# Folding a per-feature scale and bias into the next layer's weights in an eight-core MoE block kernel

## Chip, cores and metric

The kernel runs on all 8 cores of one Trainium2 chip. Each core takes one of the 8 sequences (8192 tokens of 1024 features) and computes the whole block for it; the cores exchange nothing. The metric is device microseconds of the slowest core.

## What is computed

From the reference, cut to what matters here (`xn` is the input normalised over its features; I = 2048, D = 1024, a grouped convolution with 4 taps and 8 groups, 8 experts of 512 with the best 2 chosen, and a shared expert of 1024):

```python
p = xn @ in_proj_w.T                       # 1024 -> 4096
h, gate = p[..., :I], silu(p[..., I:])
h = (conv(h) + conv_b) * gate              # grouped, causal, 4 taps
residual = h
hn = (h - mean(h)) * rsqrt(var(h) + eps) * ln_g + ln_b   # second layernorm, over 2048
m = silu(hn @ fc_w.T + fc_b) @ cproj_w.T + cproj_b       # 2048 -> 1024 -> 2048
attn = (m + residual) @ out_w.T
x = x + attn + moe(xn) + shared(xn)
```

The change concerns the line `hn` and the product with `fc_w` behind it. In the setup `ln_g` is all ones, `ln_b` and `fc_b` are all zeros; the kernel reads them as data all the same.

## The kernel before, in words

A core works through 16 tiles of 512 tokens (`for i in range(n_tiles)`, L389). Within a tile, features lie on the 128 partitions and tokens along the free dimension, so a 2048-feature tensor is 16 chunks `c` of 128x512. Every product is a run of 128x128 by 128x512 matmuls issued by one helper, `mm_job` (L213; all of them show as L221), into a PSUM bank given by `next_bank`.

All weights are cut into 54 images, "slots", of 128x4096 (1 MB in bf16), listed in `slot_order`. They pass through a ring of 6 buffers in SBUF, slot s in buffer s mod 6, once per tile. `load_slot` (L227) does it: in tile 0 GpSimd issues a DMA that reads the fp32 image and casts it to bf16 (L232), and SyncE then writes the bf16 slot back to a scratch in HBM, `wsc` (L237); in tiles 1 to 15 SyncE loads the slot from `wsc` (L244). Each slot holds 32 blocks of 128x128, so it serves 32 matmuls of a tile; the fc weights are slots 16 to 19, the cp weights slots 20 to 23.

The order on each engine is the order in which the code calls `p.add`. `Plan` finds from the declared regions which earlier operation each one must wait for, and turns that into semaphore waits; each engine carries out its own operations strictly in the order written. A DMA queue has four semaphores used in turn, so the fifth DMA waits until the first has landed.

Stages of a tile, as far as the change goes:

1. `ip`: 256 matmuls, ScalarE copies h to `hpre` (L400) and silu(gate) to `gate` (L407).
2. `cv`: the convolution from `hpre`; VectorE makes `hbuf` (L456); ScalarE squares it (L419); TensorE sums both over partitions with a column of ones (L425, L431) for the layernorm statistics.
3. Statistics on one partition (L498 to L519), then TensorE spreads the two rows over 128 partitions, into PSUM columns 0:512 (L535, 1/std) and 512:1024 (L539, -mean/std).
4. Between statistics and fc, as work for TensorE meanwhile: gate and up products of experts 0 and 1, g0, u0, g1, u1, 32 matmuls each; g0 stands ahead of L535, the other 96 matmuls behind L539. ScalarE empties each result (L531, L551, L560, L570).
5. Normalising, L573 to L594: for each of the 16 chunks VectorE does `tmp = hbuf * PS[0:512]` (L576) and `tmp = tmp + PS[512:1024]` (L582), and ScalarE does `hpre = tmp * ln_g + ln_b` into bf16 (L588). `tmp` has two halves, chunk c uses half c mod 2.
6. `fc`: 8 output blocks of 16 matmuls over `hpre`; ScalarE applies silu with the bias `fc_b` (L605).
7. `cp` (VectorE adds the residual, L622), `ow`, then experts, shared expert and output.

Of the kernel before, what the change touches and what calls it, by code (L numbers as in the profile page):

```python
# [42 lines left out]
SLOT = {k: idx for idx, k in enumerate(SLOT_ORDER)}  # L43
# [98 lines left out]
def build_nc(n_tiles):  # L142
    T = n_tiles * TT
    p = Plan()
    nc = bass.Bass("TRN2", target_bir_lowering=False)

    x_h = nc.dram_tensor("x", [T, D], F32, kind="ExternalInput").ap()
    wimg_h = nc.dram_tensor("wimg", [NSLOT, 128, SLOTC], F32, kind="ExternalInput").ap()
# [10 lines left out]
    hpre = e(nc.sbuf_tensor("hpre", [128, KI * W], BF16))  # L159
# [26 lines left out]
    qln1 = e(nc.sbuf_tensor("qln1", [128, 4], F32))  # L186
    vsc = e(nc.sbuf_tensor("vsc", [128, 8], F32))
    consts = e(nc.sbuf_tensor("consts", [128, 4], F32))
    PS = e(nc.psum_tensor("PS", [128, 3072], F32))
    PT = e(nc.psum_tensor("PT", [128, 2048], BF16))  # L190

# [11 lines left out]
    def R(t, lo, hi):  # L203
        return (t, lo, hi)
# [3 lines left out]
    def next_bank():  # L208
        b = rot["banks"][rot["i"] % len(rot["banks"])]
        rot["i"] += 1  # L210
        return b
# [12 lines left out]
    def slot_base(s):  # L224
        return (s % RING) * SLOTC
# [23 lines left out]
    def slot_ap(key, lo, hi):  # L249
        b = slot_base(SLOT[key])  # L250
        return (ring[:, b + lo:b + hi], R("ring", b + lo, b + hi))
# [11 lines left out]
    def scr_reg(base, oc):  # L263
# [4 lines left out]
          writes=[R("cvec_sb", 0, 80)], dma="q_sync")  # L268
    p.add("gpsimd", lambda: nc.gpsimd.dma_start(wrsb[:, :], wr_h),
          writes=[R("wrsb", 0, 64)], dma="q_gp")  # L270
    p.add("gpsimd", lambda: nc.gpsimd.memset(ones[:, :], 1.0),
          writes=[R("ones_sb", 0, 2)])
    p.add("gpsimd", lambda: nc.gpsimd.memset(onesrow[:, :], 1.0),
          writes=[R("onesrow", 0, 128)])
    p.add("gpsimd", lambda: nc.gpsimd.memset(consts[:, 0:1], 1e-5),
          writes=[R("consts", 0, 1)])
    p.add("gpsimd", lambda: nc.gpsimd.memset(consts[:, 1:2], -0.5),
          writes=[R("consts", 1, 2)])
    p.add("gpsimd", lambda: nc.gpsimd.memset(consts[:, 2:3], -1.0),
          writes=[R("consts", 2, 3)])  # L280
    p.add("gpsimd", lambda: nc.gpsimd.iota(tmp[:, 0:128], [[0, 128]],
          channel_multiplier=1, allow_small_or_imprecise_dtypes=True),
          writes=[R("tmp", 0, 128)])
    p.add("gpsimd", lambda: nc.gpsimd.iota(tmp[:, 512:640], [[1, 128]],
          channel_multiplier=0, allow_small_or_imprecise_dtypes=True),
          writes=[R("tmp", 512, 640)])
    p.add("vector", lambda: nc.vector.tensor_tensor(
        iden[:, :], tmp[:, 0:128], tmp[:, 512:640], ALU.is_equal),
        reads=[R("tmp", 0, 128), R("tmp", 512, 640)], writes=[R("iden", 0, 128)])
    p.add("vector", lambda: nc.vector.tensor_tensor(  # L290
        iden32[:, :], tmp[:, 0:128], tmp[:, 512:640], ALU.is_equal),
        reads=[R("tmp", 0, 128), R("tmp", 512, 640)], writes=[R("iden32", 0, 128)])
    p.add("gpsimd", lambda: nc.gpsimd.iota(tmp[0:8, 0:1024], [[1, 8], [0, 128]],
          channel_multiplier=0, allow_small_or_imprecise_dtypes=True),
          writes=[R("tmp", 0, 1024)])
    p.add("gpsimd", lambda: nc.gpsimd.iota(yacc[0:8, 0:1024], [[0, 8], [0, 128]],
          channel_multiplier=1, allow_small_or_imprecise_dtypes=True),
          writes=[R("yacc", 0, 1024)])
    p.add("vector", lambda: nc.vector.tensor_tensor(
        eh[:, :], tmp[0:8, 0:1024], yacc[0:8, 0:1024], ALU.is_equal),  # L300
        reads=[R("tmp", 0, 1024), R("yacc", 0, 1024)], writes=[R("eh", 0, 1024)])
# [87 lines left out]
    for i in range(n_tiles):  # L389
# [183 lines left out]
        for c in range(KI):  # L573
            s2 = c % 2
            p.add("vector",
                  (lambda c=c, s2=s2: nc.vector.tensor_tensor(  # L576
                      tmp[:, s2 * 512:(s2 + 1) * 512], hbuf[:, c * TT:(c + 1) * TT],
                      PS[:, 0:512], ALU.mult)),
                  reads=[R("hbuf", c * TT, (c + 1) * TT), R("PS", 0, 512)],
                  writes=[R("tmp", s2 * 512, (s2 + 1) * 512)])  # L580
            p.add("vector",
                  (lambda s2=s2: nc.vector.tensor_tensor(  # L582
                      tmp[:, s2 * 512:(s2 + 1) * 512],
                      tmp[:, s2 * 512:(s2 + 1) * 512], PS[:, 512:1024], ALU.add)),
                  reads=[R("tmp", s2 * 512, (s2 + 1) * 512), R("PS", 512, 1024)],
                  writes=[R("tmp", s2 * 512, (s2 + 1) * 512)])
            p.add("scalar",
                  (lambda c=c, s2=s2: nc.scalar.activation(  # L588
                      hpre[:, c * W + 3: c * W + 3 + TT],
                      tmp[:, s2 * 512:(s2 + 1) * 512], AF.Identity,  # L590
                      bias=cvec[:, 32 + c:33 + c], scale=cvec[:, 16 + c:17 + c])),
                  reads=[R("tmp", s2 * 512, (s2 + 1) * 512),
                         R("cvec_sb", 16 + c, 17 + c), R("cvec_sb", 32 + c, 33 + c)],
                  writes=[R("hpre", c * W + 3, c * W + 3 + TT)])  # L594

        hn_rhs = [(hpre[:, c * W + 3: c * W + 3 + TT],
                   R("hpre", c * W + 3, c * W + 3 + TT)) for c in range(KI)]
        for oc in range(8):
            if oc % 2 == 0:
                load_slot(i, ("fc", oc // 2))  # L600
            lo = next_bank()
            mm_job(wslot(("fc", oc // 2), KI, 256, oc % 2), hn_rhs, lo,
                   tag=f"fc{oc}")
            p.add("scalar",
                  (lambda oc=oc, lo=lo: nc.scalar.activation(  # L605
                      tfc[:, oc * TT:(oc + 1) * TT], PS[:, lo:lo + TT], AF.Silu,
                      bias=cvec[:, 48 + oc:49 + oc])),
                  reads=[R("PS", lo, lo + TT), R("cvec_sb", 48 + oc, 49 + oc)],
                  writes=[R("tfc", oc * TT, (oc + 1) * TT)])

        rot["banks"] = [1024, 1536, 2048, 2560, 512]
# [389 lines left out]
```

How the kernel before makes its waits and increments, by code:

```python
            def emit_stream(en):  # L884
                eng_obj = getattr(nc, en)
                for op in per_engine[en]:
                    for sem_name, val in op["waits"]:
                        eng_obj.wait_ge(sems[sem_name], val)
                    inst = op["emit"]()
                    if op["dma"] is not None:
                        inst.then_inc(sems[op["dma"]], 16)
                    elif op["inc"]:
                        inst.then_inc(sems["e_" + en], 1)
# [13 lines left out]
            @block.sync  # L907
            def _(sy):
                emit_stream("sync")
                for ln in range(NLANE):
                    sy.wait_ge(sems[f"q_sync{ln}"], counts.get(f"q_sync{ln}", 0))
# [1 line left out]
            @block.gpsimd  # L913
            def _(g):
                emit_stream("gpsimd")
                for ln in range(NLANE):
                    g.wait_ge(sems[f"q_gp{ln}"], counts.get(f"q_gp{ln}", 0))
```

## Time and profile before

| what | value |
|---|---|
| median of the 3 runs shown | 7802.6 us (6995.66 to 8048.67) |
| the profiled execution, its own time | 6996.16 us |
| its span, slowest core (7) | 6994.6 us |
| spans of the 8 cores | 6986.5 to 6994.6 us |
| TensorE busy | 6499.4 us, 93% |
| VectorE busy | 2340.3 us, 33% |
| ScalarE busy | 1863.5 us, 27% |
| GpSimd busy | 44.1 us, 1% |
| length of a tile, 1 to 15 | about 428 us |

Rows give times in microseconds, with durations of one instruction in nanoseconds in the grouped views. "Idle before, releaser" is how long the engine stood idle ahead of an instruction and what ended it. Matmuls are pipelined: one lasts 0.38 us in the records, but the next starts 0.216 us after it.

### The profile page before, as it was taken

The page shows a single profiled execution, that of the slowest core. Times are in us where ns is not written, and L with a number is a line of the kernel's source. Part 1 is how long each engine was busy: PE and PEld are TensorE (multiplying, and loading weights), DVE is VectorE, ACT ScalarE, POOL GpSimd, SP SyncE. Part 2 cuts the span into 40 slices and gives each one's busy share as a digit, 9 for nine tenths or more (in the row PEclk, how much of TensorE's full clock was granted, in tenths as well). Part 3 has the DMA queues.
Part 4 walks back from the last instruction along what each step waited for, and adds up shares of the span by engine and source line. Part 5 has one row for each costly group of instructions (what it writes and reads, how often), then busy time and mean ns, then how long its engine had stood idle before and what let it go on. Part 6 is the DMA issues. An engine that isn't in the chain of part 4 may idle for free.

```text
span 6994.6 us, 83950 instructions; the slowest of 8 cores (6986.5 to 6994.6 us)
## 1 busy us (share of the span) xinstructions
PE 6499.4 (93%) x29600; PEld 2820.0 (40%) x29600; DVE 2340.3 (33%) x3858; ACT 1863.5 (27%) x2946; POOL 44.1 (1%) x85
## 2 busy tenths in 40 slices
PE   7778998999989999899998999999998998999988
PEld 3333443434434344343443434444343443434434
DVE  1232333423334242332423334233342333423234
ACT  3213223232232322323232232322323223232221
POOL 0000000000000000000000000000000000000000
PEclk9999999999999999999999999999999999999999
DMA  9995334433434344344443434433433433434433
GB/s 205 223 214 188 136 139 148 145 139 145 150 133 145 141 146 160 121 146 143 145 157 127 145 142 143 154 127 139 151 145 139 145 142 141 144 141 144 150 121 115
DMA packets 149780, 1035.19 MB, mean 148 GB/s; under 512 B 15488, under 2 KB 15488, under 8 KB 31872
## 3 DMA queue, kind: packets, MB, share of 16 engines
q1 hardware_dynamic: 133008, 939.62, 37.5%
q0 software_dynamic: 16368, 90.20, 6.8%
q8 instruction: 251, 4.11, 0.2%
q14 instruction: 153, 1.25, 0.1%
HBM read 996.22 MB, written 90.18 MB: 155 GB/s over the span
## 4 chain that ended last, share of the span: by engine, by line
PE 82%; DMA 7%; DVE 5%; issue 3%; ACT 2%; another core or an unknown queue 0%; DVEq 0%; ACTq 0%; SPq 0%; POOL 0%; POOLq 0%
PE PS L221 79%; DMA ring<-wimg 5%; DVE tmp L576 2%; DMA wsc<-ring 2%; PE PS L425 1%; DVE tmp L582 1%; PE PS L431 1%; ACT xnf L380 0%; PE PS L771 0%; DVE xtok L857 0%; ACT hpre L588 0%; DVE scr L717 0%; PE PT L366 0%; ACT L509 0%; ACT L531 0%
## 5 line engine op out<-in xcount | busy, mean ns | idle before, releaser
L221 PE MATMUL PS<-xnf,ring 128*128 128x512 bf16 x14336 | 3168.4, 383 | 44.7 <-DMA ring<-wimg 32.3
L221 PEld LDWEIGHTS PS<-xnf,ring 128*128 128x128 bf16 x14336 | 1403.0, 99 | 1774.3 <-issue 142.9
L221 PE MATMUL PS<-hpre,ring 128*128 128x512 bf16 x4096 | 1042.4, 400 | 225.2 <-ACT hpre L588 219.4
L221 PE MATMUL PS<-scr,ring 128*128 128x512 bf16 x5120 | 1139.8, 382 | 27.2 <-DMA ring<-wimg 18.9
L737 DVE TENSOR_TENSOR yacc<-yacc,PS 128x512 f32<-128x512 f32 x1024 | 691.2, 687 | 1241.1 <-PE PS L221 1240.2
L221 PEld LDWEIGHTS PS<-scr,ring 128*128 128x128 bf16 x5120 | 500.6, 98 | 641.1 <-issue 55.9
L221 PEld LDWEIGHTS PS<-hpre,ring 128*128 128x128 bf16 x4096 | 390.3, 100 | 860.3 <-issue 472.8
L756 ACT ACTIVATE scr<-PS 128x512 bf16<-128x512 f32 x384 | 228.8, 597 | 1023.2 <-PE PS L221 1006.8
L221 PE MATMUL PS<-tfc,ring 128*128 128x512 bf16 x2048 | 448.4, 381 | 8.9 <-DMA ring<-wimg 8.9
L221 PE MATMUL PS<-gate,ring 128*128 128x512 bf16 x2048 | 445.1, 379 | 8.5 <-DMA ring<-wimg 8.5
L622 DVE SCALAR_TENSOR_TENSOR gate<-PS,cvec_sb,hbuf 128x512 bf16<-128x512 f32 x256 | 192.3, 751 | 724.1 <-PE PS L221 724.1
L857 DVE TENSOR_TENSOR xtok<-xtok,PT 128x1024 f32<-128x1024 f32 x64 | 73.9, 1216 | 831.4 <-PE PT L848 831.2
L767 ACT CAST scr<-PS 128x512 bf16<-128x512 f32 x384 | 224.8, 585 | 447.2 <-PE PS L221 447.2
L456 DVE SCALAR_TENSOR_TENSOR hbuf<-PS,cvec_sb,gate 128x512 bf16<-128x512 f32 x256 | 192.3, 751 | 434.3 <-PE PS L221 432.2
L221 PEld LDWEIGHTS PS<-tfc,ring 128*128 128x128 bf16 x2048 | 200.8, 98 | 254.1 <-issue 15.2
L221 PEld LDWEIGHTS PS<-gate,ring 128*128 128x128 bf16 x2048 | 200.2, 98 | 251.0 <-issue 10.3
L576 DVE TENSOR_TENSOR tmp<-hbuf,PS 128x512 f32<-128x512 bf16 x256 | 174.5, 682 | 346.4 <-ACT hpre L588 322.9
L419 ACT ACTIVATE sqscr<-hbuf 128x512 bf16<-128x512 bf16 x256 | 161.2, 630 | 476.2 <-DVE hbuf L456 450.6
L588 ACT ACTIVATE hpre<-tmp,cvec_sb 128x512 bf16<-128x512 f32 x256 | 206.8, 814 | 135.3 <-DVE tmp L582 135.3
L781 DVE TENSOR_TENSOR scr<-scr,PS 128x512 bf16<-128x512 bf16 x384 | 237.5, 681 | 0.0
L407 ACT ACTIVATE gate<-PS 128x512 bf16<-128x512 f32 x256 | 152.7, 597 | 293.5 <-PE PS L221 293.5
L400 ACT CAST hpre<-PS 128x512 bf16<-128x512 f32 x256 | 150.2, 587 | 287.1 <-PE PS L221 287.1
(96 smaller groups left out, 2153.8 us busy)
## 6 DMA issues: line engine op xcount, KB each, us to landing
ring<-wsc SPq DMA_DIRECT2D x810, 1024.0 KB, 5.0
ring<-wimg POOLq DMA_DIRECT2D x54, 1024.0 KB, 31.2
wsc<-ring SPq DMA_DIRECT2D x54, 1024.0 KB, 26.6
xtok<-x SPq DMA_DIRECT2D x16, 2048.0 KB, 10.4
y<-xtok POOLq DMA_DIRECT2D x16, 2048.0 KB, 7.4
cvec_sb<-cvec SPq DMA_DIRECT2D x1, 40.0 KB, 2.0
wrsb<-wrimg POOLq DMA_DIRECT2D x1, 16.0 KB, 10.1
```

Source lines behind the costliest of these rows:

```text
L221: nc.tensor.matmul(PS[0:mh, lo:lo + TT], la, ra, start=st, stop=sp)),
L400: (lambda oc=oc, lo=lo: nc.scalar.copy(hpre[:, oc * W + 3: oc * W + 3 + TT], PS[:, lo:lo + TT])),
L407: (lambda g=g, lo=lo: nc.scalar.activation(gate[:, g * TT:(g + 1) * TT], PS[:, lo:lo + TT], AF.Silu)),
L419: (lambda c=c, sq=sq: nc.scalar.activation(sqscr[:, sq * TT:(sq + 1) * TT], hbuf[:, c * TT:(c + 1) * TT], AF.Square)),
L456: (lambda oc=oc, lo=lo: nc.vector.scalar_tensor_tensor(hbuf[:, oc * TT:(oc + 1) * TT], PS[:, lo:lo + TT], cvec[:, oc:oc + 1], gate[:, oc * ...
L576: (lambda c=c, s2=s2: nc.vector.tensor_tensor(tmp[:, s2 * 512:(s2 + 1) * 512], hbuf[:, c * TT:(c + 1) * TT], PS[:, 0:512], ALU.mult)),
L588: (lambda c=c, s2=s2: nc.scalar.activation(hpre[:, c * W + 3: c * W + 3 + TT], tmp[:, s2 * 512:(s2 + 1) * 512], AF.Identity, bias=cvec[:, ...
L622: (lambda oc=oc, lo=lo: nc.vector.scalar_tensor_tensor(gate[:, oc * TT:(oc + 1) * TT], PS[:, lo:lo + TT], cvec[:, 56 + oc:57 + oc], hbuf[: ...
L737: (lambda oc=oc, lo=lo: nc.vector.tensor_tensor(yacc[:, oc * TT:(oc + 1) * TT], yacc[:, oc * TT:(oc + 1) * TT], PS[:, lo:lo + TT], ALU.add)),
L756: (lambda dst=dst, lo=lo: nc.scalar.activation(dst, PS[:, lo:lo + TT], AF.Silu)),
L767: (lambda dst=dst, lo=lo: nc.scalar.copy(dst, PS[:, lo:lo + TT])),
L781: nc.vector.tensor_tensor(ha, sa, PS[:, 0:512], ALU.mult)),
```

## The change

The scale `ln_g` is moved out of the activations and into the fc weights, and `ln_b` into a bias. VectorE's second operation (now L584) writes `hpre` directly, and ScalarE's L588 is gone in all tiles. In tile 0 alone, ahead of the fc matmuls, the four fc slots are loaded one after the other (L598); of each slot, TensorE first multiplies the unscaled weights by `ln_b` as a one-column moving operand (L611, 128 matmuls in all), VectorE adds `fc_b` to give `fbias` (L617), then scales the slot in the ring in 16 pieces of 128x256 by `ln_g` (L626), and SyncE writes the scaled slot to `wsc` (L634). Later tiles load the scaled slots as before. The silu reads `fbias` in place of `fc_b`.

```diff
             p.add("vector",
-                  (lambda s2=s2: nc.vector.tensor_tensor(
-                      tmp[:, s2 * 512:(s2 + 1) * 512],
+                  (lambda c=c, s2=s2: nc.vector.tensor_tensor(
+                      hpre[:, c * W + 3: c * W + 3 + TT],
                       tmp[:, s2 * 512:(s2 + 1) * 512], PS[:, 512:1024], ALU.add)),
...
-            p.add("scalar",
-                  (lambda c=c, s2=s2: nc.scalar.activation(
-                      hpre[:, c * W + 3: c * W + 3 + TT],
-                      tmp[:, s2 * 512:(s2 + 1) * 512], AF.Identity,
-                      bias=cvec[:, 32 + c:33 + c], scale=cvec[:, 16 + c:17 + c])),
...
+        if i == 0:
+            p.add("vector", lambda: nc.vector.tensor_copy(
+                lnbbf[:, :], cvec[:, 32:48]),
...
+            for j in range(4):
+                sidx = SLOT[("fc", j)]
+                bb = slot_base(sidx)
+                p.add("gpsimd",
+                      (lambda sidx=sidx, bb=bb: nc.gpsimd.dma_start(
+                          ring[:, bb:bb + SLOTC], wimg_h[sidx])),
...
+                for jj2 in range(2):
...
+                    for c in range(KI):
...
+                               nc.tensor.matmul(PS[0:128, lo:lo + 1], la,
+                                                lnbbf[:, c:c + 1],
+                                                start=(c == 0), stop=(c == KI - 1))),
...
+                          (lambda oc2=oc2, lo=lo: nc.vector.scalar_tensor_tensor(
+                              fbias[:, oc2:oc2 + 1], PS[0:128, lo:lo + 1], 1.0,
+                              cvec[:, 48 + oc2:49 + oc2], ALU.mult, ALU.add)),
...
+                for c in range(KI):
...
+                          (lambda j=j, c=c, lo2=lo2: nc.vector.tensor_scalar_mul(
+                              slot_ap(("fc", j), lo2, lo2 + 256)[0],
+                              slot_ap(("fc", j), lo2, lo2 + 256)[0],
+                              cvec[:, 16 + c:17 + c])),
...
+                p.add("sync",
+                      (lambda sidx=sidx, bb=bb: nc.sync.dma_start(
+                          wsc_h[sidx], ring[:, bb:bb + SLOTC])),
...
-            if oc % 2 == 0:
+            if i != 0 and oc % 2 == 0:
                 load_slot(i, ("fc", oc // 2))
...
-                      bias=cvec[:, 48 + oc:49 + oc])),
+                      bias=fbias[:, oc:oc + 1])),
```

ScalarE in every tile, before: the copies and silus of g0, u0, g1, u1 (out `scr`), the 16 normalising operations, the 8 silus of fc.

```order
L531 ACTIVATE scr<-PS 128x512 x4
L551 CAST scr<-PS 128x512 x4
L560 ACTIVATE scr<-PS 128x512 x4
L570 CAST scr<-PS 128x512 x4
L588 ACTIVATE hpre<-tmp,cvec_sb 128x512 x16
L605 ACTIVATE tfc<-PS,cvec_sb 128x512 x8
```

ScalarE at the same place now:

```order
L533 ACTIVATE scr<-PS 128x512 x4
L553 CAST scr<-PS 128x512 x4
L562 ACTIVATE scr<-PS 128x512 x4
L572 CAST scr<-PS 128x512 x4
L648 ACTIVATE tfc<-PS,fbias 128x512 x8
```

The row that wrote `hpre` is gone; in the order of before it stood behind all twelve copies and silus that follow the spreading of the statistics.

TensorE in tile 0, from the spreading of the statistics (`onesrow`) to fc, before:

```order
L535 MATMUL PS<-abbf,onesrow 128x512
L539 MATMUL PS<-abbf,onesrow 128x512
L221 MATMUL PS<-xnf,ring 128x512 x96
L221 MATMUL PS<-hpre,ring 128x512 x128
L221 MATMUL PS<-tfc,ring 128x512 x128
```

TensorE in tile 0 now:

```order
L537 MATMUL PS<-abbf,onesrow 128x512
L541 MATMUL PS<-abbf,onesrow 128x512
L223 MATMUL PS<-xnf,ring 128x512 x96
L611 MATMUL PS<-lnbbf,ring 128x1 x128
L223 MATMUL PS<-hpre,ring 128x512 x128
L223 MATMUL PS<-tfc,ring 128x512 x128
```

The 128 one-column matmuls, which read all four fc slots, stand ahead of the first fc matmul. In tiles 1 to 15 the row L611 is absent.

VectorE in tile 0 now, from the last of the 16 normalising pairs to the residual additions of `cp` (before, L582 was followed by L622 at once):

```order
L578 TENSOR_TENSOR tmp<-hbuf,PS 128x512
L584 TENSOR_TENSOR hpre<-tmp,PS 128x512
L591 CAST lnbbf<-cvec_sb 128x16
L617 SCALAR_TENSOR_TENSOR fbias<-PS,cvec_sb 128x1 x2
L626 TENSOR_SCALAR ring<-ring,cvec_sb 128x256 x16
L617 SCALAR_TENSOR_TENSOR fbias<-PS,cvec_sb 128x1 x2
L626 TENSOR_SCALAR ring<-ring,cvec_sb 128x256 x16
```

These two rows (L617, L626) come four times in all, once for each fc slot, and then the residual additions.

## Rows read from the trace of the kernel before

**Rows 1.** Cores: span and mean granted TensorE clock.

```profile
core 7: 6994.6 us, clock 0.963
die 0 (median of its cores): 6991.2 us, clock 0.963
```

**Rows 2.** Waits of TensorE, whole span: us in total, times, longest us.

```profile
PE PS L221 <- ACT hpre L588: 219.4, 253, 1.8
PE PS L221 <- DMA ring<-wimg: 74.3, 36, 3.9
```

**Rows 3.** Line L588: who waited for it (us, times).

```profile
  DVE tmp L576: 322.9, 16
```

**Rows 4.** Timeline of tile 2: start us, us, engine, instruction [idle before <-releaser].

```profile
1089.72 0.69 DVE L576 TENSOR_TENSOR tmp<-hbuf,PS 128x512 f32<-128x512 bf16 x1 [1.47 <-PE PS L535]
1090.33 20.88 PE L221 MATMUL PS<-xnf,ring 128*128 128x512 bf16 x96 [0.50 <-ACT scr L531]
...
1111.30 0.59 ACT L570 CAST scr<-PS 128x512 bf16<-128x512 f32 x1 [1.14 <-PE PS L221]
1111.78 1.52 ACT L588 ACTIVATE hpre<-tmp,cvec_sb 128x512 bf16<-128x512 f32 x2
1112.70 0.69 DVE L576 TENSOR_TENSOR tmp<-hbuf,PS 128x512 f32<-128x512 bf16 x1 [20.11 <-ACT hpre L588]
...
1112.85 0.38 PE L221 MATMUL PS<-hpre,ring 128*128 128x512 bf16 x1 [1.64 <-ACT hpre L588]
...
1114.09 0.68 DVE L576 TENSOR_TENSOR tmp<-hbuf,PS 128x512 f32<-128x512 bf16 x1
...
1133.30 26.39 PE L221 MATMUL PS<-hpre,ring 128*128 128x512 bf16 x113 [0.80 <-ACT hpre L588]
1159.53 5.78 PE L221 MATMUL PS<-tfc,ring 128*128 128x512 bf16 x26
```

**Rows 5.** Timeline of tile 9, TensorE, the same place.

```profile
4088.41 20.88 PE L221 MATMUL PS<-xnf,ring 128*128 128x512 bf16 x96 [0.49 <-ACT scr L531]
4131.38 27.49 PE L221 MATMUL PS<-hpre,ring 128*128 128x512 bf16 x113 [0.80 <-ACT hpre L588]
4158.71 6.64 PE L221 MATMUL PS<-tfc,ring 128*128 128x512 bf16 x30
```

**Rows 6.** Windows: busy us (count) of PE, PEld, DVE, ACT, POOL; PEclk, DMA, GB/s.

```profile
1120.00:1130.00 10.00, 4.10 (x7) 0.73 (x7) 9.27 (x15) 5.69 (x8) 0.00 (x0) 0.50 0.00 1
1150.00:1160.00 10.00, 10.00 (x48) 4.48 (x47) 0.00 (x0) 1.63 (x4) 0.00 (x0) 1.00 0.32 109
200.00:210.00 10.00, 10.00 (x48) 4.47 (x47) 0.00 (x0) 2.06 (x3) 0.72 (x2) 1.00 1.00 215
```

**Rows 7.** Groups by line and form, VectorE: count, busy us, mean ns, idle before.

```profile
L788 DVE TENSOR_TENSOR scr<-scr 128x512 bf16<-128x512 bf16 x384 | 136.8, 419 | 0.0
L356 DVE TENSOR_SCALAR xntok<-xtok,mln,rln 128x1024 bf16<-128x1024 f32 x64 | 47.6, 809 | 0.7 <-ACT rln L349 0.7
L473 DVE COPY hpre<-hpre 128x48 bf16<-128x48 bf16 x15 | 3.0, 199 | 0.0
```

**Rows 8.** Timeline of tile 0, TensorE: fc, then the first two cp slots.

```profile
191.07 26.47 PE L221 MATMUL PS<-hpre,ring 128*128 128x512 bf16 x113 [0.80 <-ACT hpre L588]
218.98 7.07 PE L221 MATMUL PS<-tfc,ring 128*128 128x512 bf16 x32 [1.44 <-DMA ring<-wimg]
228.55 8.75 PE L221 MATMUL PS<-tfc,ring 128*128 128x512 bf16 x32 [2.51 <-DMA ring<-wimg]
```

**Rows 9.** Timeline of tile 0, GpSimd: casts of slots 21, 22 and 23.

```profile
199.66 0.53 POOL L232 DMA_DIRECT2D ring<-wimg  x1 [7.63 <-DMA wsc<-ring]
208.50 0.53 POOL L232 DMA_DIRECT2D ring<-wimg  x1 [8.31 <-DMA wsc<-ring]
218.25 0.53 POOL L232 DMA_DIRECT2D ring<-wimg  x1 [9.22 <-DMA wsc<-ring]
```

**Rows 10.** Timeline of tile 0, SyncE's queue: write-backs of slots 19 and 20.

```profile
209.39 0.32 SPq L237 DMA_DIRECT2D wsc<-ring  x1
218.97 0.32 SPq L237 DMA_DIRECT2D wsc<-ring  x1
```

**Rows 11.** Groups by line and form, TensorE: the smallest matmuls of the kernel.

```profile
L697 PE MATMUL PS<-iden,rwtok 128*8 128x128 f32 x64 | 9.6, 273 | 0.0
```

**Rows 12.** Timeline of tile 2, TensorE: four of these matmuls in a row.

```profile
1214.78 0.60 PE L697 MATMUL PS<-iden,rwtok 128*8 128x128 f32 x4
```

More of the change, by code:

```diff
@@ L188, in build_nc @@
     consts = e(nc.sbuf_tensor("consts", [128, 4], F32))
+    fbias = e(nc.sbuf_tensor("fbias", [128, 8], F32))
+    lnbbf = e(nc.sbuf_tensor("lnbbf", [128, 16], BF16))
     PS = e(nc.psum_tensor("PS", [128, 3072], F32))
@@ L581, in build_nc @@
             p.add("vector",
-                  (lambda s2=s2: nc.vector.tensor_tensor(
-                      tmp[:, s2 * 512:(s2 + 1) * 512],
+                  (lambda c=c, s2=s2: nc.vector.tensor_tensor(
+                      hpre[:, c * W + 3: c * W + 3 + TT],
                       tmp[:, s2 * 512:(s2 + 1) * 512], PS[:, 512:1024], ALU.add)),
                   reads=[R("tmp", s2 * 512, (s2 + 1) * 512), R("PS", 512, 1024)],
-                  writes=[R("tmp", s2 * 512, (s2 + 1) * 512)])
-            p.add("scalar",
-                  (lambda c=c, s2=s2: nc.scalar.activation(
-                      hpre[:, c * W + 3: c * W + 3 + TT],
-                      tmp[:, s2 * 512:(s2 + 1) * 512], AF.Identity,
-                      bias=cvec[:, 32 + c:33 + c], scale=cvec[:, 16 + c:17 + c])),
-                  reads=[R("tmp", s2 * 512, (s2 + 1) * 512),
-                         R("cvec_sb", 16 + c, 17 + c), R("cvec_sb", 32 + c, 33 + c)],
-                  writes=[R("hpre", c * W + 3, c * W + 3 + TT)])
+                  writes=[R("hpre", c * W + 3, c * W + 3 + TT)])
@@ new lines, in build_nc @@
+        if i == 0:
+            p.add("vector", lambda: nc.vector.tensor_copy(
+                lnbbf[:, :], cvec[:, 32:48]),
+                reads=[R("cvec_sb", 32, 48)], writes=[R("lnbbf", 0, 16)])
+            for j in range(4):
[4 more added lines that the diff above has]
+                          ring[:, bb:bb + SLOTC], wimg_h[sidx])),
+                      reads=[R("wimg", sidx * SLOTC, (sidx + 1) * SLOTC)],
+                      writes=[R("ring", bb, bb + SLOTC)], dma="q_gp",
+                      tag=f"cast{sidx}")
+                for jj2 in range(2):
+                    oc2 = 2 * j + jj2
+                    lo = next_bank()
+                    for c in range(KI):
+                        la, lreg = slot_ap(("fc", j), c * 256 + jj2 * 128,
+                                           c * 256 + (jj2 + 1) * 128)
+                        p.add("tensor",
+                              (lambda la=la, c=c, lo=lo:
+                               nc.tensor.matmul(PS[0:128, lo:lo + 1], la,
+                                                lnbbf[:, c:c + 1],
+                                                start=(c == 0), stop=(c == KI - 1))),
+                              reads=[lreg, R("lnbbf", c, c + 1)],
+                              writes=[R("PS", lo, lo + TT)], tag=f"c1.{oc2}")
+                    p.add("vector",
+                          (lambda oc2=oc2, lo=lo: nc.vector.scalar_tensor_tensor(
+                              fbias[:, oc2:oc2 + 1], PS[0:128, lo:lo + 1], 1.0,
+                              cvec[:, 48 + oc2:49 + oc2], ALU.mult, ALU.add)),
+                          reads=[R("PS", lo, lo + TT),
+                                 R("cvec_sb", 48 + oc2, 49 + oc2)],
+                          writes=[R("fbias", oc2, oc2 + 1)])
+                for c in range(KI):
+                    lo2 = c * 256
+                    p.add("vector",
+                          (lambda j=j, c=c, lo2=lo2: nc.vector.tensor_scalar_mul(
+                              slot_ap(("fc", j), lo2, lo2 + 256)[0],
+                              slot_ap(("fc", j), lo2, lo2 + 256)[0],
+                              cvec[:, 16 + c:17 + c])),
+                          reads=[R("ring", bb + lo2, bb + lo2 + 256),
+                                 R("cvec_sb", 16 + c, 17 + c)],
+                          writes=[R("ring", bb + lo2, bb + lo2 + 256)])
+                p.add("sync",
+                      (lambda sidx=sidx, bb=bb: nc.sync.dma_start(
+                          wsc_h[sidx], ring[:, bb:bb + SLOTC])),
+                      reads=[R("ring", bb, bb + SLOTC)],
+                      writes=[R("wsc", sidx * SLOTC, (sidx + 1) * SLOTC)],
+                      dma="q_sync", tag=f"wb{sidx}")
@@ L606, in build_nc @@
                       tfc[:, oc * TT:(oc + 1) * TT], PS[:, lo:lo + TT], AF.Silu,
-                      bias=cvec[:, 48 + oc:49 + oc])),
-                  reads=[R("PS", lo, lo + TT), R("cvec_sb", 48 + oc, 49 + oc)],
+                      bias=fbias[:, oc:oc + 1])),
+                  reads=[R("PS", lo, lo + TT), R("fbias", oc, oc + 1)],
                   writes=[R("tfc", oc * TT, (oc + 1) * TT)])
```

## The prediction

> **What bounds the kernel now.** I read the view of the cores first. All eight cores are alike: the slowest has a span of 6994.6 us and a mean granted clock of 0.963, and the median of the other die is 6991.2 us [rows 1]. So one core's trace stands for all. TensorE is busy for 93% of the span, and what can be won is its waiting. The waits of TensorE say for what it waits [rows 2]: 219.4 us in 253 waits for ScalarE's normalising line L588, at most 1.8 us each, and then 74.3 us for the fp32 casts of the weights. The casts are made in tile 0 only.
>
> Small waits that come some 16 to a tile look like a chain that is slower than its reader. The view of line L588 shows that something else stands ahead of it [rows 3]: VectorE's L576 waited for L588 16 times, once per tile, for 322.9 us in all, some 20 us each time. The timeline of tile 2 shows why [rows 4]. VectorE starts its first chunk at 1089.72, as soon as the statistics are spread. It can do two chunks, since `tmp` has two halves, and then must wait for ScalarE to empty the first half. But L588 stands in ScalarE's order behind the twelve copies of g0, u0, g1 and u1, and the last of these (L570) waits for TensorE's last product and starts at 1111.30. L588 follows at 1111.78, and VectorE comes back at 1112.70, after 20.11 us idle. By then TensorE has finished the 96 matmuls that were meant as cover (from 1090.33, for 20.88 us). It now takes fc matmuls at VectorE's pace, one per 1.39 us (the starts of L576 at 1112.70 and 1114.09), up to 1133.30, and works freely only from there.
>
> The windows show a second cost [rows 6]: in 1120 to 1130, with one matmul per 1.39 us, the granted clock is 0.50, which is the lower of the two levels (1.2 GHz), and in 1150 to 1160, in dense work, it is 1.00 (2.4 GHz). The clock fell during the starved stretch and comes back some us into the dense one.
>
> **The change part by part. First, the starved stretch in tiles 1 to 15.** With L588 gone, nothing on ScalarE stands between VectorE and `hpre`. L584 reads one half of `tmp` and writes a chunk, and the wait for the half is now one of VectorE for itself, which is over when the next chunk begins. So VectorE does all 16 chunks in one go, beside the 96 matmuls.
>
> - VectorE is done at 1089.72 + 16 x 1.39 = 1111.96, given that the pair keeps its pace with `hpre` as its output. The nearest row for a write of bf16 to `hpre` by VectorE is the copy of 48 elements in 199 ns [rows 7], which is no sign of a slow write. The bound from the other side is my guess of the worst, that the pair pays for the write as much again as the slowest bf16 pass of this size costs, 0.42 us (L788) [rows 7]: 1.81 us per chunk.
> - A matmul starts every (20.88 - 0.38) / 95 = 0.2158 us [rows 4]. The 96 are over at 1090.33 + 96 x 0.2158 = 1111.05. The first fc block takes the chunks in order and reaches chunk 15 at 1111.05 + 15 x 0.2158 = 1114.28, 2.3 us after it is there. No wait is left. The pace at which one appears is (1114.28 - 1089.72) / 16 = 1.53 us per chunk; at 1.81 us it is 4.4 us per tile.
> - The 128 fc matmuls then end at 1111.05 + 128 x 0.2158 = 1138.67, and the next stage starts there. Before, it started at 1159.53 [rows 4]. The gain is 20.9 us.
> - In tile 9 the same sum is 4088.41 + 224 x 0.2158 = 4136.75 against 4158.71 [rows 5], 22.0 us. The two tiles differ in how long the 113 matmuls behind the starved stretch take, 26.39 against 27.49 us. I take 21.4 us as the mean of all. That is 15 x 21.4 = 321 us. It holds the wait, the matmuls at VectorE's pace and the low clock, so it is more than the 219.4 us in the table of waits.
>
> ScalarE gets 16 operations fewer per tile; it waited there for others, so that is worth nothing by itself. What is late next in this stretch is nothing down to the 2.3 us of slack. The weights come in time: in dense windows the DMA share is 0.32 [rows 6], and six slots are 6 x 32 x 0.2158 = 41 us of matmuls ahead.
>
> **Second, tile 0.** Here the casts set the pace: the DMA share is 1.00 in 200 to 210 [rows 6], and the cp slots start when their cast lands, 218.98 and 228.55, 9.6 us apart for 6.9 us of matmuls [rows 8]. So what TensorE loses to the starved stretch in tile 0 passes while transfers run, and its removal is worth nothing. The added work is this:
>
> - 128 one-column matmuls. No such small one is in the trace. The smallest output is 128 columns of fp32, four in 0.60 us with their last one's duration (273 ns each by record) [rows 11, 12]: a start every 0.11 us. The bounds are 0 and 0.216 us (a full matmul), I take 0.11. That is 32 x 0.11 = 3.5 us per slot; for slots 16 to 18 it lies in time in which TensorE waits for the next cast anyway.
> - 64 scalings of 128x256 on VectorE. Below is the 48-element copy, 199 ns; above is the 512-element pass, 419 ns [rows 7]. The pass with a scalar over 1024 elements takes 809 ns, a quarter of which is 202 ns, so I take 0.2 us: 3.2 us per slot (bound 6.7 us).
> - What counts is the order. Slot 19 has landed when its write-back is issued, at 209.39 [rows 10]. Only then come its one-column matmuls, and the fc matmuls stand behind them on TensorE: they start at about 213 in place of being mostly done, and end near 213 + 128 x 0.2158 + 2 for the low clock = 243, against 218 before [rows 8]. The scaling of slot 19 has 20 us until the fourth pair of blocks needs it.
> - Slot 22 reuses the buffer of slot 16, which now is free only after the first two fc blocks, at about 222 in place of 208.50; slot 23 at 229 in place of 218.25 [rows 9]. GpSimd's queue is held behind these casts. Two casts (slots 20 and 21) and two write-backs are still on their way at 209.4, about 20 us of DMA at 9.6 us a pair, so the DMA engines have work until about 229 and the late cast finds them busy. TensorE then catches up, at 6.9 us a slot against 9.6. Bounds are 0 and the full delay of 14 us; I take 5 us.
>
> The Trainium skill has a rule that speaks against this part (page "SBUF — State Buffer", section "Who interferes with whom"): a scalar pass of VectorE in a mode that uses both port pairs shuts GpSimd out of them for the whole instruction, and GpSimd must write the descriptors of its casts there. By it a cast issue could be held up by scalings, at most 3.2 us per slot by my estimate above, which would move tile 0 by some us and not the sum's first digit. No row here shows the two side by side, so this is not tested by the trace.
>
> **The sum.** The profiled execution took 6996.2 us, which is the lowest of the three runs shown to within 1 us, while their median is 7802.6; the durations are from this execution, so I predict against it. 6996.2 - 321 + 5 = 6680 us.
>
> **Rivals.** *VectorE becomes the bound of the fc stage.* If the write to `hpre` costs 0.42 us more, each tile keeps 4.4 us of wait and some us at the low clock, say 7: 6680 + 15 x 7 = 6785. For it: the destination starts at an odd element, which `tmp` did not. Against: the copy above and the closeness of all the 512-element passes that read PSUM.
>
> *The transfers of tile 0 pass the delay on in full.* 6680 - 5 + 14, and twice the scaling bound, 13: about 6702. For it: the chain through the ring; against: the DMA backlog.
>
> *The change doesn't do what it says*, because TensorE still waits for something else at the same place, say the slot of the fc weights: then only the chain's pace is mended, perhaps 5 us per tile, 6920. Against: the first fc matmul waited for L588 [rows 4], and the ring was full, with DMA at 0.00 in 1120 to 1130 [rows 6].
>
> *The clock falls in the longer dense work (the slower side).* Each tile has a stretch of 20 us at light load on all eight cores, at 0.50. Without it TensorE works densely almost without a break. If that brought a lower granted clock in the dense stages, the price is of another order: the three runs shown of this same program differ by 7802.6 - 6995.7 = 807 us, so conditions exist that cost that much, and the time would be 6680 + 807 = 7487 us. It decides from a clock about 4.5% lower in the dense stages on, where the gain of 316 us is gone. Against it: dense windows are at 1.00 [rows 6] and the core's mean is 0.963 [rows 1], with all of the loss near starved stretches.
>
> The Trainium skill (page "TensorE: Matmul & The Clock Gate", section "Seeing it yourself", the second warning) describes a peak-current limit at 13/16 of the clock for a die with three or more cores in dense matmuls. This trace disagrees: eight cores work densely at 1.00.
>
> **How the numbers follow.** My forecast has a chance of 0.83, VectorE as the bound 0.06, tile 0 in full 0.04, not doing what it says 0.03, the lower clock 0.04. The range is 6650 to 6765: below by 2 us more per tile, above to 5 us less per tile or a full tile 0. A measurement of this kernel can tell about 2%, here 140 us. Faster by over 2% (under 6856) are the first three, 0.93; the fourth is within 2%, 0.03; the fifth is slower, 0.04.
>
> **What would show it.** In the profile after: no wait of VectorE longer than 3 us inside the 16 pairs; waits of TensorE at the fc matmuls near 0 in tiles 1 to 15; the pair at 1.39 us; a tile of about 407 us in place of 428; the granted clock at 1.00 through fc; the mean clock above 0.97; in tile 0 fc from about 213 to 243, and the second tile's fc within some us of where it was less 21. A pair slower than 1.53 us, dense windows below 1.00, or a tile 0 longer by more than 14 us would make it wrong.

## The result and the profile after

The changed kernel takes 6691.89 us, the median of 8 runs; the ratio of its time to that of the kernel before is 0.957 (95% interval 0.955 to 0.958), 4.3% faster. The forecast was 6680 us, from 6650 to 6765, that is 0.955 of the profiled execution.

In the profiled execution of the changed kernel cores 0 to 3 ran at a lower granted clock, as both kernels do in part of their executions, so all rows of it below are of core 7, whose clock was not lowered, and where a run below has no interval its spans are of such cores. The view of the cores:

```profile
core 1: 7773.0 us, clock 0.830
...
core 7: 6690.5 us, clock 0.984
die 0 (median of its cores): 7740.3 us, clock 0.830
die 1 (median of its cores): 6686.6 us, clock 0.984
```

Core 7 went from 6994.6 [rows 1] to 6690.5 us, 304 us less. The waits of TensorE on core 7, whole span (us in total, times, longest us):

```profile
PE PS L223 <- DMA ring<-wimg: 52.0, 27, 3.6
PE PT L368 <- DVE xntok L358: 50.5, 16, 25.5
PE PS L752 <- DVE scr L760: 43.8, 16, 2.7
PE PS L611 <- DMA ring<-wimg: 35.2, 4, 17.3
...
PE PS L223 <- DVE yacc L873: 4.2, 4, 1.0
PE PS L223 <- ACT tfc L648: 4.2, 4, 1.0
```

The 219.4 us for the normalising line [rows 2] are gone, and no wait has taken their place at the fc matmuls of tiles 1 to 15. Two things are new. The one-column matmuls (L611) wait for the casts of tile 0; with them the waits for casts are 87.2 us in all, where they were 74.3. And four times each, for 1.0 us, TensorE waits for L648, the silu of fc, and for L873, the addition of the shared expert; neither wait is in the table of the kernel before. They come back below, at the version without the fold.

The timeline of tile 2, which answers to [rows 4] (start us, us, engine, instruction):

```profile
1070.07 0.69 DVE L578 TENSOR_TENSOR tmp<-hbuf,PS 128x512 f32<-128x512 bf16 x1 [1.47 <-PE PS L537]
...
1070.68 20.88 PE L223 MATMUL PS<-xnf,ring 128*128 128x512 bf16 x96 [0.50 <-ACT scr L533]
...
1091.40 27.98 PE L223 MATMUL PS<-hpre,ring 128*128 128x512 bf16 x128
...
1091.71 0.69 DVE L584 TENSOR_TENSOR hpre<-tmp,PS 128x512 bf16<-128x512 f32 x1
...
1119.21 2.97 PE L223 MATMUL PS<-tfc,ring 128*128 128x512 bf16 x13
```

The 96 covering matmuls are followed at once by all 128 fc matmuls, in 27.98 us. VectorE's last pair begins its second half at 1091.71, 21.64 us after its first chunk began; chunk 15 is due at 1070.68 + 111 x 0.2158 = 1094.63, so 2.2 us of slack are left. From VectorE's first chunk to the cp stage it is 1119.21 - 1070.07 = 49.1 us, against 1159.53 - 1089.72 = 69.8 us before [rows 4].

The groups of VectorE by line and form (count, busy us, mean ns, idle before), with the changed and one of the new operations:

```profile
L584 DVE TENSOR_TENSOR hpre<-tmp,PS 128x512 bf16<-128x512 f32 x256 | 176.7, 690 | 27.1 <-DVE tmp L578 0.5
L626 DVE TENSOR_SCALAR ring<-ring,cvec_sb 128x256 bf16<-128x256 bf16 x64 | 12.9, 282 | 0.3 <-issue 0.3
```

The same view of TensorE, the one-column matmuls:

```profile
L611 PE MATMUL PS<-lnbbf,ring 128*128 128x1 bf16 x128 | 3.9, 165 | 35.2 <-DMA ring<-wimg 35.2
```

The write of bf16 to `hpre` costs 690 ns. The scalings take 12.9 us of busy time for 64 (0.20 us each; the mean of 282 ns counts their overlap).

Windows of core 7 through the fc stage, which answer to [rows 6] (PE, PEld, DVE, ACT, POOL busy; PEclk; DMA; GB/s):

```profile
1090.00:1100.00 10.00, 10.00 (x48) 4.47 (x46) 2.19 (x4) 2.47 (x4) 0.00 (x0) 1.00 0.40 120
1100.00:1110.00 10.00, 10.00 (x48) 4.47 (x46) 0.00 (x0) 2.06 (x3) 0.00 (x0) 1.00 0.51 197
```

The clock stays at the upper level, where it was 0.50 before. Tile 0, TensorE, which answers to [rows 8]:

```profile
170.44 0.97 PE L611 MATMUL PS<-lnbbf,ring 128*128 128x1 bf16 x32 [2.43 <-DMA ring<-wimg]
178.34 0.99 PE L611 MATMUL PS<-lnbbf,ring 128*128 128x1 bf16 x32 [6.93 <-DMA ring<-wimg]
196.64 0.99 PE L611 MATMUL PS<-lnbbf,ring 128*128 128x1 bf16 x32 [17.31 <-DMA ring<-wimg]
206.13 0.99 PE L611 MATMUL PS<-lnbbf,ring 128*128 128x1 bf16 x32 [8.50 <-DMA ring<-wimg]
206.99 30.31 PE L223 MATMUL PS<-hpre,ring 128*128 128x512 bf16 x128
237.14 25.20 PE L223 MATMUL PS<-tfc,ring 128*128 128x512 bf16 x116
```

GpSimd's casts of slots 21 and 22 in tile 0 [rows 9]:

```profile
197.25 0.53 POOL L234 DMA_DIRECT2D ring<-wimg  x1 [7.07 <-PE PS L611]
217.04 0.53 POOL L234 DMA_DIRECT2D ring<-wimg  x1 [19.26 <-PE PS L223]
```

Windows from the last one-column matmuls on, with the DMA share in the last column but one [rows 6]:

```profile
200.00:211.00 11.00, 4.87 (x42) 2.33 (x43) 5.04 (x26) 0.00 (x0) 0.00 (x0) 0.50 1.01 214
...
220.00:230.00 10.00, 10.00 (x48) 4.47 (x47) 0.00 (x0) 2.06 (x3) 0.53 (x1) 1.00 1.01 213
240.00:250.00 10.00, 10.00 (x48) 4.54 (x47) 4.26 (x6) 0.00 (x0) 0.53 (x1) 1.00 1.02 220
```

The cast of slot 22 went out 8.5 us later than before, and the DMA engines were still fully busy, so there was a backlog of transfers. TensorE ran from fc into cp without a wait. Ahead of fc it had waited for the casts, with little but the one-column matmuls between, and its clock was at the lower level (0.50 up to 211), so the fc matmuls of tile 0 took longer: 30.31 us for 128, against 27.98 in tile 2.

### The profile page after: what moved, and what is told of

Its sections match the earlier page's. It is cut to its first block, busy times and chain, and to the rows that moved or that the text cites. A ratio compares the mean times of both kernels' runs of the same rounds, so it can differ in the third digit from the quotient of the medians.

```text
span 7773.0 us, 83605 instructions; the slowest of 8 cores (6680.5 to 7773.0 us)
## 1 busy us (share of the span) xinstructions
PE 7501.1 (97%) x29728; PEld 3075.3 (40%) x29728; DVE 2357.1 (30%) x3931; ACT 1662.6 (21%) x2690; POOL 44.2 (1%) x85
## 4 chain that ended last, share of the span: by engine, by line
PE 91%; DMA 6%; DVE 1%; issue 1%; ACT 1%; POOL 0%; DVEq 0%; ACTq 0%; SPq 0%; POOLq 0%
PE PS L223 88%; DMA ring<-wimg 5%; DMA wsc<-ring 1%; PE PS L427 1%; PE PS L433 1%; PE PS L814 0%; ACT xnf L382 0%; DVE xtok L900 0%; DVE scr L760 0%; PE PT L368 0%; PE PT L891 0%; PE PS L752 0%; DVE xntok L358 0%; DMA ring<-wsc 0%; ACT lgsb L483 0%
## 5 line engine op out<-in xcount | busy, mean ns | idle before, releaser
L223 PE MATMUL PS<-xnf,ring 128*128 128x512 bf16 x14336 | 3728.1, 431 | 39.8 <-DMA ring<-wimg 29.8
L223 PEld LDWEIGHTS PS<-xnf,ring 128*128 128x128 bf16 x14336 | 1530.7, 108 | 2195.7 <-issue 1944.0
L223 PE MATMUL PS<-scr,ring 128*128 128x512 bf16 x5120 | 1350.9, 432 | 15.8 <-DMA ring<-wimg 15.3
L223 PE MATMUL PS<-hpre,ring 128*128 128x512 bf16 x4096 | 1082.7, 426 | 2.7 <-DMA ring<-wimg 2.7
L223 PEld LDWEIGHTS PS<-scr,ring 128*128 128x128 bf16 x5120 | 551.3, 108 | 787.6 <-issue 715.4
L223 PEld LDWEIGHTS PS<-hpre,ring 128*128 128x128 bf16 x4096 | 416.7, 106 | 647.7 <-issue 566.3
L223 PE MATMUL PS<-tfc,ring 128*128 128x512 bf16 x2048 | 522.5, 426 | 4.2 <-ACT tfc L648 4.2
L223 PE MATMUL PS<-gate,ring 128*128 128x512 bf16 x2048 | 522.5, 426 | 0.0
L799 ACT ACTIVATE scr<-PS 128x512 bf16<-128x512 f32 x384 | 229.5, 598 | 1244.0 <-DVE scr L824 696.4
L824 DVE TENSOR_TENSOR scr<-scr,PS 128x512 bf16<-128x512 bf16 x384 | 237.5, 680 | 0.0
L854 DVE TENSOR_TENSOR scr<-scr,PS 128x512 bf16<-128x512 bf16 x128 | 88.1, 688 | 448.2 <-PE PS L223 448.2
L843 ACT ACTIVATE scr<-PS 128x512 bf16<-128x512 f32 x128 | 76.5, 598 | 602.4 <-PE PS L223 602.4
```

Source lines behind the costliest of these rows:

```text
L223: nc.tensor.matmul(PS[0:mh, lo:lo + TT], la, ra, start=st, stop=sp)),
L799: (lambda dst=dst, lo=lo: nc.scalar.activation(dst, PS[:, lo:lo + TT], AF.Silu)),
L824: nc.vector.tensor_tensor(ha, sa, PS[:, 0:512], ALU.mult)),
L854: (lambda oc=oc, lo=lo: nc.vector.tensor_tensor(scr[:, 4096 + oc * TT:4096 + (oc + 1) * TT], scr[:, oc * TT:(oc + 1) * TT], PS[:, lo:lo + ...
```

## The experiments

The theory: TensorE was starved because L588 stood, in ScalarE's order, behind twelve operations that wait for TensorE itself. The rivals: ScalarE's work as such had to go; the two halves of `tmp` were the cause; VectorE's pace is what fc depends on; tile 0 pays for the fold.

**Position alone, no folding.** The kernel before, with chunks handed out after each of the twelve products, in the loops of u0, g1 and u1:

```diff
+            norm_some(((oc + 1) * 4 + 3) // 3 - 1)
+            norm_some(((oc + 5) * 4 + 3) // 3 - 1)
+            norm_some(((oc + 9) * 4 + 3) // 3 - 1)
...
-        for c in range(KI):
+        for c in range(pos[0], KI):
+            norm_chunk(c)
```

> The kernel before, with ScalarE's 16 normalising operations kept but placed between the twelve copies and silus instead of behind them (4 chunks per 3 products); no weight is folded. If the position in ScalarE's order was the whole cause, the last chunk is there at about the time the first fc block needs it and the starved stretch is gone: 20 to 21 us per tile, 6680 to 6710 us, the same as the changed kernel within 0.3%. If it is ScalarE's work that had to go (the rival: 16 x 0.81 us beside 12 x 0.59 us is 20 us of ScalarE in 21 us of cover), waits stay on both engines: 5 us or more per tile are left, 6760 us or more.

Measured: 6684.9 us in the profiled execution, all eight cores alike (6679.2 to 6683.3 us). ScalarE still does its 16 operations of 0.81 us. Core 4's waits of TensorE:

```profile
PE PS L221 <- ACT hpre L559: 7.8, 15, 0.6
```

From 219.4 to 7.8 us. The position was the cause: from the statistics of tile 1 to those of tile 15 this kernel needs 5711.1 us (mean of its eight cores) and the changed kernel 5712.2 us (cores 4 to 7), against 5996.8 us before. What the fold does for the steady tiles, a reordering does as well. ScalarE's work itself is worth little, but not nothing: the version with neither that work nor the fold, below, needs 5701.0 us, 0.7 us less per tile.

**More buffers, position untouched.** The kernel before, with 16 places for the intermediate:

```diff
-            s2 = c % 2
+            s2 = c % 8
+            tb, tn = ((xntok, "xntok"), (tfc, "tfc"))[c // 8]
```

> The kernel before with its order untouched, but with 16 buffers for the intermediate of the normalising (bf16, in two tensors that are idle there) in place of two halves of tmp. VectorE can then do all 16 pairs beside the cover, as in the changed kernel, and only ScalarE's 16 operations still stand behind the copies, at some 0.72 us a piece. If the place in ScalarE's order is the cause, half of the stretch stays: the last chunk at about 1123.7 in place of 1132.3 on tile 2's clock, 9 to 11 us gained per tile, 6830 to 6860 us. If the two halves of tmp were the cause (rival), the gain is the whole 20 us, 6690 us. If both are irrelevant, 6995 us.

Measured: ratio 0.978 (0.973 to 0.983), an interval that reaches past 2%, but with every core near one value: the profiled execution has 6837.6 to 6840.9 us on the eight cores, some 154 us less than before. Core 3's timeline of ScalarE at tile 2:

```profile
1100.39 0.59 ACT L570 CAST scr<-PS 128x512 bf16<-128x512 f32 x1 [1.14 <-PE PS L221]
1100.88 5.77 ACT L589 ACTIVATE hpre<-xntok,cvec_sb 128x512 bf16<-128x512 bf16 x8
```

Core 3's windows there (PE, PEld, DVE, ACT, POOL busy; PEclk; DMA; GB/s):

```profile
1102.00:1112.00 10.00, 7.78 (x15) 1.45 (x15) 0.00 (x0) 10.00 (x15) 0.00 (x0) 0.58 0.25 97
1112.00:1122.00 10.00, 9.88 (x42) 4.18 (x42) 0.00 (x0) 2.36 (x4) 0.00 (x0) 0.91 0.30 107
```

VectorE had done its pairs by then (0.00 in the window), and ScalarE's chain of one operation per 0.72 us starved TensorE in its turn, 15 matmuls in 10 us. Half of the gain, as the theory has it: the buffers alone were not the cause.

**VectorE slowed down, a little and much.** The changed kernel with one more pass behind each pair, of 32 or of 512 elements (`n` stands for either):

```diff
+            p.add("vector",
+                  (lambda c=c: nc.vector.tensor_tensor(
+                      sqscr[:, 0:n], hbuf[:, c * TT:c * TT + n],
+                      PS[:, 0:n], ALU.mult)),
...
```

> The changed kernel with one small VectorE pass of 128x32 behind each of the 16 pairs. The pace of a chunk becomes 1.5 to 1.58 us, close to the 1.53 us at which the prediction says that the first wait appears. Expected: 0 to 1 us of wait per tile, 6690 to 6710 us. If the slack is not 2.3 us per tile but none, the cost is 16 x 0.15 = 2.4 us per tile and more, 6730 us.

> The changed kernel with one more VectorE pass of 128x512 (a product into an unused scratch) behind each of the 16 pairs, which makes the pace of a chunk about 2.0 us. By the prediction's slack (1.53 us per chunk) the last chunk is then there 15 x 2.0 + 1.5 = 31.5 us after the start in place of the 24.6 at which it is due: 6.9 us of wait per tile and some 2 us at the low clock, in 16 tiles less tile 0: 6692 + 15 x 9 = 6825 us (6790 to 6850). If VectorE's pairs were not what the fc stage depends on, it stays at 6692.

Measured with 32: cores 4 to 7 at 6686.7 to 6688.2 us, the same as in the changed kernel (6680.5 to 6690.5), at a pace of 1.49 us per chunk. Two first operations in a row on core 5:

```profile
1070.66 0.69 DVE L578 TENSOR_TENSOR tmp<-hbuf,PS 128x512 f32<-128x512 bf16 x1 [1.47 <-PE PS L537]
...
1072.15 0.68 DVE L578 TENSOR_TENSOR tmp<-hbuf,PS 128x512 f32<-128x512 bf16 x1
```

Measured with 512: the pace is 1.98 us, cores 0 to 3 at 6815.2 to 6818.9 us, 131 us more by the medians of the dies, with this wait on core 0:

```profile
PE PS L223 <- DVE hpre L584: 88.3, 60, 1.6
```

So the first wait appears between 1.49 and 1.98 us, where the prediction put 1.53. From the statistics of tile 1 to those of tile 15 the cost is 5840.5 - 5712.2 = 128.3 us, 9.2 us per tile, of which 88.3 / 15 = 5.9 us is wait. The rest goes with the clock, whose mean over the span is 0.975 in place of 0.984.

**Tile 0 without the fold.** The changed kernel without L591 to L634, and with the silu's bias from `fc_b`:

> The changed kernel without anything in tile 0 that folds: no one-column matmuls, no scaling, the fc slots loaded as before, the silu's bias read from fc_b (ln_g and ln_b are left out of the computation). If the fold is hidden behind the casts of tile 0, as the traces now suggest, this runs in the same time as the changed kernel, 6690 +- 5 us. If the prediction's 5 us for it, or the full bound of 14 to 22 us, are real, it is faster by that.

Measured: faster, by about the full bound that the expectation names. The profiled execution says little as a whole, since its cores 2 and 3 (6690.0 and 6689.3 us) had a mean clock of 0.972 and 0.973, and no core had more. In the five other executions 18 cores have a mean clock of 0.986 to 0.988 and spans of 6661.4 to 6670.9 us, with a median of 6664.5; the cores of the changed kernel that were not lowered have 6678.2 to 6691.0 us, with a median of 6684.9. The two were taken at different times, and the kernel before had a median of 6986.8 us beside this version and 6993.4 us in its own profile. So the fold costs 14 to 20 us, about three times what the prediction took. The interleaved version, which was run beside this one, has 6680.4 us, 16 us more than it.

The cost lies in two places. Most of it is in tiles 1 to 15, where the two kernels run the same operations but for the tensor that holds the silu's bias. From the statistics of tile 1 to those of tile 15 (the starts of L541), the version without the fold needs 5701.5 and 5700.4 us on its two cores that were not lowered there (2 and 3), the changed kernel 5711.1 to 5713.0 us; behind tile 15's statistics the difference is 1 us more. The code shows what can differ. The fold calls `next_bank` eight times more in tile 0, which shifts the order of the PSUM banks in all later tiles. Counted through the code, the first cp product of tiles 3, 7, 11 and 15 then takes the bank that the last fc block has just filled, and the first ip product of tiles 2, 6, 10 and 14 that of the last product of the shared expert. These are the eight waits of 1.0 us for L648 and L873 of the table above: on core 7 they come at 1527.4 us, in tile 3, at 963.2 us, in tile 2, and then every fourth tile. Every version with the fold has them, and none without it. They are 8.4 of the 12 us; for the rest I have no row, and a version with the fold and the old order of banks was not run.

The other part is in tile 0, from its statistics to those of tile 1. Without the fold it is 503.5 us (cores 0, 1, 4 and 5, 500.5 to 505.9), in the changed kernel 511.2 us (cores 4 to 7, 506.7 to 514.4), and in the two other folded versions that were run beside this one 507.0 us (the pass of 512) and 509.0 us (the routing row moved, below). So the fold costs 4 to 8 us there. Before, with the starved stretch and no fold, it was 512.2 us (eight cores, 508.7 to 515.3), so the changed kernel's tile 0 is no longer than it was.

**What is left, and a faster version.** The largest short wait left is that for the second routing row (43.8 us above). The changed kernel with that row placed behind expert 2's gate matmuls:

```diff
         emit_rw_tt(0, SG)
-        emit_rw_tt(1, UU)
...
+            if ex == 2:
+                emit_rw_tt(1, UU)
```

> The changed kernel with the routing row of expert 1 (its spreading matmul and the eight products behind it) placed after the 32 gate matmuls of expert 2 instead of right behind that of expert 0. In the changed kernel TensorE waits 2.7 us in every tile for VectorE's four products to free the PSUM bank, 43.8 us in all, and the granted clock falls to half behind it for some 3 us. If both go, 16 x (2.7 + 1.5) = 67 us: 6625 us. If only the wait goes and the clock still falls at the remaining short waits: 6692 - 44 = 6648 us. A rival: VectorE's products of expert 1 then come later and the wait moves to the up product of expert 2, whose copies need that buffer: no change.

Measured: cores 4 to 7 at 6598.3 to 6608.0 us, 82 us less than in the changed kernel by the medians of die 1 (6604.2 and 6686.6). The wait itself was 43.8 us, and the mean clock rose from 0.984 to 0.992, so the other half is clock. On core 7 of the changed kernel the wait stands behind a shorter one, with a single matmul between them:

```profile
1175.92 0.37 PE L752 MATMUL PS<-rwf,eh 8*128 8x512 bf16 x1 [0.85 <-ACT rwf L746]
1179.03 0.58 PE L752 MATMUL PS<-rwf,eh 8*128 8x512 bf16 x1 [2.73 <-DVE scr L760]
```

Windows of core 7 of the changed kernel, the 10 us with the wait, the 10 behind it, and the first 4 of these alone:

```profile
1170.00:1180.00 10.00, 6.41 (x30) 2.63 (x29) 3.60 (x8) 1.64 (x3) 0.00 (x0) 0.89 0.50 188
1180.00:1190.00 10.00, 10.00 (x37) 4.01 (x36) 3.95 (x9) 3.67 (x5) 0.00 (x0) 0.77 0.00 0
1180.00:1184.00 4.00, 4.00 (x11) 1.41 (x10) 3.95 (x9) 0.79 (x1) 0.00 (x0) 0.50 0.00 0
```

Windows of core 7 of this version, at the same work:

```profile
1155.00:1165.00 10.00, 9.15 (x45) 3.99 (x43) 3.82 (x8) 3.97 (x6) 0.00 (x0) 1.00 0.31 106
1165.00:1175.00 10.00, 10.00 (x47) 4.42 (x46) 5.10 (x10) 2.94 (x5) 0.00 (x0) 1.00 0.42 132
```

The two waits together brought the clock down to half; the wait of 0.85 us alone, which is still there in this version (1157.87), did not. Covering the 2.7 us is worth about twice their length.

The same move on the interleaved version:

> The interleaved kernel (ScalarE's normalising between the copies, no fold) with the routing row of expert 1 placed after the gate matmuls of expert 2. The two gains are in different stages and should add: 6681 - 83 = 6598 us, against 6598 to 6608 for the changed kernel with the same move. If the clock's return is what the gains share, they overlap and it is 6610 or more.

Measured: ratio 0.944 (0.940 to 0.949); die 1 at 6607.2 us. It is 9 us above the 6598 us of the sum of the two gains, and the sum lies inside the interval.

And with the first routing row and the router's transposes covered too:

> The kernel of the run before, with two more short waits of TensorE covered: the routing row of expert 0 follows the first 8 gate matmuls of expert 2 (0.9 us of wait per tile), and the four small transposes of the router's logits follow the second block of g0 (0.9 us per tile, and the statistics start earlier). By the waits alone 16 x 1.8 = 29 us: 6570 us. If VectorE's later products or the silus of expert 2 behind them hold TensorE, less, down to 6598 us or a little slower.

Measured: six cores at 6567.6 to 6574.5 us, two at 6598.5 and 6598.8. Repeated, and beside it the same three moves on the changed kernel:

> The same kernel as the version that covers all the short waits without a fold, again with more rounds, for an interval against the kernel before: 6570 us, ratio 0.939.

> The changed kernel (with the fold) and all three moves of the last run of the batch before: both routing rows and the router's small transposes placed behind other matmuls. If folding and interleaving are two ways to the same end, this equals the interleaved version, 6570 us (6560 to 6585). If the fold is worth something of its own (the interleaved version still shows 0.6 us of wait for ScalarE per tile), it is up to 10 us faster; if its tile 0 costs, up to 10 us slower.

Measured: in the repetition cores 4 to 7 at 6568.3 to 6576.2 us; its shortest run of 8 is 6581.46 us, and no interval came of it. The folded version has 6569.3 to 6576.9 us on all eight cores of its profiled execution. The two are the same. Against the profiled executions that is 6.0% below the kernel before and 1.7% below the changed kernel, and it needs no fold. A version with these moves and neither ScalarE's normalising work nor the fold was not run.

## Why the prediction was right or wrong

The mechanism was right, and the time lies in the range. Two steps failed: the reference that the time was given against, and the cost of the fold, which the sum put at 5 us in tile 0 and at nothing in all later tiles.

*The starved stretch.* Right in its mechanism and place: VectorE runs through in one go, the pair keeps 1.39 us with `hpre` as output, and the slack is 2.2 us where 2.3 were forecast. The term was 21.4 us per tile, 321 us in all. Without the fold it would have held: from the statistics of tile 1 to those of tile 15 the kernel before needs 5996.8 us and the version without the fold 5701.0 us, 21.1 us less per tile. In the changed kernel it was 20.3 us per tile (5711.1 us on core 4, where it was 5997.4 before). What the sum left out is that the fold's products shift the order of the PSUM banks in every later tile; in every fourth tile TensorE then waits 1.0 us for the last silu of fc and 1.0 us for the last product of the shared expert. These waits are 8.4 us of the 12 us that the fold costs over tiles 1 to 15, and the sum has no term for them.

*Tile 0.* I took 5 us of added cost, and nothing for the removal of the starved stretch there. The fold costs 4 to 8 us in it, as forecast in size. The removal was not worth nothing: the whole kernel without the fold is 322 us faster than the kernel before that was run beside it, of which tiles 1 to 15 have about 317, so tile 0 gained some 5 us. The two cancel, and between its statistics and tile 1's the changed kernel is 1 us shorter on average; the rival by which tile 0 passes its delay on in full, with 14 us and more, is refuted. The order, the late cast (forecast at 222, was at 217.04) and the backlog of the DMA came as forecast. One-column matmuls start every 0.026 us, not 0.11, and slot 19 was there at 206.13, not 209.39, so fc began at 207 and not at 213.

*The sum.* -321 + 5 = -316 us; measured on core 7 -304. Of the 12 us between them, 18 are the first term (303 us on this core), and 6 the other way are tile 0.

*What the sum stands against.* The step that misleads is the one which took the profiled execution, 6996.2 us, as the reference, although the median of the three runs shown was 7802.6. A reader who holds 6680 against that median would have expected 14% and finds 4.3% in the comparison. Over more runs the medians are 7078.74 before (10 runs) and 6691.89 after. The three runs were too few for their median to be the reference, and the prediction should have stated its ratio, 0.955, beside the time; measured was 0.957.

*The rivals.* VectorE as the bound: refuted by 690 ns for the write, and priced by the padded kernel: 9.2 us per tile at 1.98 us per chunk. Not doing what it says: refuted, since no wait for the fc weights took the place of that for L588. The lower clock: on cores 4 to 7 dense windows stay at 1.00 and the mean rose from 0.963 to 0.984. In the same execution the dense windows of core 1 are at 0.81:

```profile
3000.00:3020.00 20.00, 20.00 (x78) 8.30 (x77) 14.76 (x23) 5.91 (x10) 0.00 (x0) 0.81 0.30 105
```

The Trainium skill's limit at 13/16 of the clock (page "TensorE: Matmul & The Clock Gate", section "Seeing it yourself") has that number, 0.8125. I wrote that the trace disagreed, and one profiled execution was too little to say so: here cores 0 to 3 agree with it. The page has the limit come whenever three cores of a die work densely; with that the runs do disagree, since cores 4 to 7 of this execution, and all eight cores of the kernel before in its profile, work densely at 1.00. Whether denser work makes such a clock more frequent is open: no run here was made to tell.

*The Trainium skill's rule on VectorE and GpSimd* (page "SBUF — State Buffer", section "Who interferes with whom"). The prediction had no row with the two side by side. The changed kernel has one on core 7, where the cast of slot 18 was issued during the scalings of slot 17:

```profile
179.67 3.23 DVE L626 TENSOR_SCALAR ring<-ring,cvec_sb 128x256 bf16<-128x256 bf16 x16
179.97 0.53 POOL L598 DMA_DIRECT2D ring<-wimg  x1 [35.40 <-PE PS L611]
```

The issue took 0.53 us, as before [rows 9], and the 16 scalings 3.23 us, where those of slot 16, with no issue beside them, took 3.22 us. On the eight cores the issues inside scalings took 0.53 to 0.61 us. So nothing like the 3.2 us that I named shows here. The trace does not say in which mode the scalings ran.

## What to carry to other kernels

When an engine waits once per tile for a long time and its consumer many times for a short time, look at what stands ahead of the releaser on its own engine: an operation whose inputs were ready early may stand behind ones that wait for the very work meant as its cover. Reordering (interleaving) gave as much as folding, with no change to the mathematics. Count what a one-time preparation leaves behind, too: the fold cost 14 to 20 us, most of it in the later tiles, where it had changed which PSUM bank comes next. Then price a wait by its clock: where the granted clock falls behind a wait, covering a 2.7 us wait was worth 5 us per tile.

## What was not expected of the hardware

A TensorE wait of 2.7 us, shortly behind one of 0.85 us, took the granted clock to half in the stretch behind it (0.50 in the first 4 us, 0.77 in the mean of 10 us), so that its removal brought 82 us for 43.8 us of waiting. And matmuls of one column start every 0.026 us with their own 128x128 weights (32 in 0.97 us, of which 0.165 us is the last one's own duration), an eighth of the 0.216 us of those with 512 columns.
